# Second score products on 32-row tiles, two heads at a time, with float32 tasks and the start-up reordered

**Profiler page.** How to read it: one execution, slowest core, us unless ns; L and a number is a source line. 1 busy time by engine, 2 the same in 40 slices (tenths; PEclk the granted TensorE clock), 3 DMA queues, 4 the chain that set the end, 5 groups by cost and what they waited for, 6 DMA issues and landing times.

```text
span 483.1 us, 8148 instructions
## 1 busy us (share of the span) xinstructions
PE 425.8 (88%) x2908; PEld 297.0 (61%) x2908; DVE 372.0 (77%) x472; ACT 318.5 (66%) x482; POOL 140.8 (29%) x252
## 2 busy tenths in 40 slices
PE   4218799999899998999789899979999999999995
PEld 2105465556555555556456566857788888888883
DVE  6178877866777777678887337999788888888886
ACT  2403677767576675776657666886677777777773
POOL 6310234437627467167127650100000000000000
PEclk9655999999999999999989998999999999999999
DMA  7787235524465644555243165304354562222202
GB/s 248 209 246 165 65 107 132 178 71 128 111 192 149 211 103 143 182 148 156 81 154 117 59 179 219 115 18 111 113 175 174 190 195 94 89 87 87 88 1 90
DMA packets 43113, 64.96 MB, mean 134 GB/s; under 512 B 10064, under 2 KB 21728, under 8 KB 42880
## 3 DMA queue, kind: packets, MB, share of 16 engines
q1 hardware_dynamic: 41680, 63.62, 43.7%
q10 hardware_dynamic: 1392, 0.80, 0.6%
HBM read 47.49 MB, written 17.69 MB: 135 GB/s over the span
## 4 chain that ended last, share of the span: by engine, by line
PE 64%; DVE 26%; issue 4%; ACT 3%; DMA 0%; POOL 0%; ACTq 0%; DVEq 0%
PE banks L1217 16%; DVE maxes L778 14%; PE banks L1118 9%; PE banks L1132 9%; PE banks L1204 5%; PE banks L1206 5%; PE banks L1205 5%; PE banks L1102 5%; DVE k_pad L952 2%; DVE probs L948 2%; PE banks L1040 2%; PE banks L1033 2%; PE banks L1074 1%; PE banks L1052 1%; PE banks L1029 1%
## 5 line engine op out<-in xcount | busy, mean ns | idle before, releaser
L602 ACT ACTIVATE probs<-banks 128x512 f32<-128x512 f32 x256 | 137.7, 598 | 65.3 <-PE banks L1118 64.3
L778 DVE TENSOR_REDUCE maxes<-banks 128x4 f32<-128x2048 f32 x64 | 146.3, 2286 | 21.5 <-PE banks L1102 21.3
L1118 PE MATMUL banks<-q_shift,k_pad 128*128 128x256 f32 x512 | 100.1, 318 | 0.4 <-ACT probs L602 0.2
L1118 PEld LDWEIGHTS banks<-q_shift,k_pad 128*128 128x128 f32 x512 | 72.2, 194 | 30.5 <-issue 18.2
L948 DVE TENSOR_TENSOR probs<-probs,v_one 128x1024 f32<-128x1024 f32 x64 | 78.3, 1225 | 13.5 <-ACT probs L673 12.4
L679 ACT ACTIVATE k_pad<-probs 128x1024 fp32r<-128x1024 f32 x64 | 67.9, 1061 | 28.4 <-PE banks L1217 18.6
L952 DVE TENSOR_TENSOR k_pad<-probs,k_pad 128x1024 fp32r<-128x1024 f32 x64 | 78.9, 1233 | 8.3 <-ACT k_pad L679 2.8
L673 ACT ACTIVATE probs<-banks,b 128x1024 f32<-128x1024 f32 x64 | 71.4, 1117 | 18.9 <-PE banks L1206 18.8
L1132 PE MATMUL banks<-probs,v_one 128*32 128x256 f32 x1024 | 70.3, 393 | 0.0
L1217 PE MATMUL banks<-k_pad 128*128 128x512 f32 x192 | 49.6, 395 | 4.2 <-DVE k_pad L952 4.2
L1102 PE MATMUL banks<-k_pad,q_stack 32*128 32x512 f32 x256 | 34.5, 528 | 20.4 <-DVE maxes L778 18.3
(11 more groups left out here) (139 smaller groups left out, 492.2 us busy)
## 6 DMA issues: line engine op xcount, KB each, us to landing
v_one<-expert_weights SPq DMA_DIRECT2D x32, 512.0 KB, 3.8
k_pad<-k_rows SPq DMA_DIRECT2D x128, 64.0 KB, 2.1
k_rows<-k_hi SPq DMA_DIRECT2D x16, 256.0 KB, 3.2
q_stack<-q_rows SPq DMA_DIRECT2D x32, 128.0 KB, 2.8
w_raw<-in_experts SPq DMA_DIRECT2D x16, 256.0 KB, 3.7
k_pad<-w_kept SPq DMA_DIRECT2D x16, 256.0 KB, 5.0
w_kept<-w_hi SPq DMA_DIRECT2D x12, 256.0 KB, 3.4
w_kept<-w_lo SPq DMA_DIRECT2D x12, 256.0 KB, 3.7
```

The lines of the kernel that those rows point to most:

```text
L602: act.activation(probs[:, kt:kt + 2, i, :], bank_of("unit", u).rearrange("p (k q) -> p k q", k=2), ACT.Exp, scale=SCALE).then_inc(exp_done, 1)
L778: dve.tensor_reduce(maxes[:, b % 2, qt, g, :], sc, AX_X, ALU.max).then_inc(max_done, 1)
L1118: last = pe.matmul(bank[:, s * NQ:(s + 1) * NQ], k_pad[u // 8 % KBUFS][:, i, (kt + s) * P:(kt + s + 1) * P], q_shift[:, u // 16 % 2, g % 2 ...
```

**Old kernel.**

| what | value |
|---|---|
| time, median of 3 runs | 487.35 us (486.19 to 487.52) |
| profiled execution: its own time, its span | 484.92 us, 483.1 us |
| busy: TensorE / VectorE / ScalarE / GpSimd | 425.8 / 372.0 / 318.5 / 140.8 us |
| chain that ended last | PE 64%, DVE 26%, issue 4%, ACT 3% |
| TensorE in 100 to 150 us | 47.22 us busy, granted clock 1.00 |
| TensorE in 20 to 36 us | 4.46 us busy, granted clock 0.50 |

**Computes.**

```python
q = LN(x) @ Wq.T + bq;  k = ctx @ Wk.T + bk;  v = ctx @ Wv.T + bv
scores = einsum('bqhd,bkhd->bhqk', q, k) / sqrt(8)      # mask: all true in these inputs
x = x + tanh(g_xattn) * (softmax(scores) @ v @ Wo.T + bo)
probs = softmax(LN(x) @ router_w + router_b)            # top 4 of 16 experts
x = x + tanh(g_ffn) * sum_e(c_e * (gelu(LN(x) @ w1_e + b1_e) @ w2_e + b2_e))
```

**Modification.** A unit now multiplies only the 32 rows that hold its head. Two units of neighbouring heads are issued alternately, on two row tiles and into two banks, and both banks must be free before the first of the four matmuls. The small float32 tasks that VectorE reads (transposed heads, output projection, logits) go to the end of the block, behind the values; only the transposed maxima stay between the first two units and `scores`, as a matmul of float32r by an identity. VectorE runs one row maximum further ahead. At the start, `x`, the queries and their scratch go by batch and by group, VectorE normalises the first batch in place of GpSimd, the mask is loaded earlier, and batch 1's projections are issued between the first `scores`.

```diff
 ORDER (banks of the three in turn):
-            ORDER += [("unit", HG * k), ("unit", HG * k + 1), for_dve, ("unit", HG * k + 2), ("unit", HG * k + 3), for_act]
+            is_max = for_dve is not None and for_dve[0] == "max_t"
+            ORDER += [("unit", HG * k), ("unit", HG * k + 1), for_dve if is_max else None, ("unit", HG * k + 2),
+                      ("unit", HG * k + 3), for_act, None if is_max else for_dve]
 scores_t:
-                bank = next_bank("unit", u)
+                pair = [(u % HG, next_bank("unit", u)), (u % HG + 1, next_bank("unit", u + 1))]
                 for s in range(2):
-                    last = pe.matmul(bank[:, s * NQ:(s + 1) * NQ],
-                                     k_pad[u // 8 % KBUFS][:, i, (kt + s) * P:(kt + s + 1) * P],
-                                     q_shift[:, u // 16 % 2, g % 2, :], start=not masked, stop=not masked or s == 1)
-                last.then_inc(st_full, 1)
+                    for i, bank in pair:
+                        tile = slice(R * i, R * (i + 1))
+                        last = pe.matmul(bank[:, s * NQ:(s + 1) * NQ],
+                                         k_pad[u // 8 % KBUFS][tile, i, (kt + s) * P:(kt + s + 1) * P],
+                                         q_shift[tile, u // 16 % 2, g % 2, :], start=not masked, stop=not masked or s == 1)
+                        if s:
+                            last.then_inc(st_full, 1)
 transpose_max:
-                    last = pe.transpose(bank[:, q * P:(q + 1) * P], neg_m[:, m % 2, q, :], ident[:, :])
+                    last = pe.matmul(bank[:, q * P:(q + 1) * P], neg_m[:, m % 2, q, :], ident_r[:, :], start=True, stop=True)
 attention:
                 for n in range(LEAD - 1):
                     scores(n, masked)
+                    second_batch(n)          # project_k(1), bv_wide matmul and transpose_xn(1), project_q(1)
...
                     scores_t(HG * k, masked)
-                    scores_t(HG * k + 1, masked)
-                    if for_dve:              # heads_t, max_t, wo, logits
+                    if name == "max_t":
+                        transpose_max(at, next_bank(name, at))
                     if k + LEAD < B * BLOCKS:
                         scores(k + LEAD, masked)
                     scores_t(HG * k + 2, masked)
-                    scores_t(HG * k + 3, masked)
                     (values as before)
                     if for_act:
                         tasks[for_act[0]](for_act[1], next_bank(*for_act))
+                    if name.startswith("heads_t"):
+                        transpose_heads(at, int(name[-1]), next_bank(name, at))
+                    elif name in ("wo", "logits"):
+                        tasks[name](at, next_bank(name, at))
 VectorE, loop over k:
-                n = k + LEAD - 1
+                if task == "max_t":
+                    shift(at)
+                n = k + LEAD
                 if n < B * BLOCKS:
                     row_max(n)
 VectorE, statistics of the later rows of x: in one block before, over three blocks now
-                if b == 0 and kk == 1:
-                    x_statistics(slice(2 * QT, TT), 4 * QT + 11)
+                if b == 0 and 1 <= kk < 4:
+                    x_statistics(slice(2 * QT, TT), 2 * LN_FIRST, kk - 1)
 TensorE, ahead of the loop: batch 0 and the flag alone
             project_k(0, bank_of("k", 0))
-            project_v(0, bank_of("v", 0))
             transpose_xn(0, bank_of("xn_t", 0))
             project_q(0, bank_of("q", 0))
-            (project_k(1), the matmul with bv_wide, transpose_xn(1), project_q(1))
+            project_v(0, bank_of("v", 0))
             pe.matmul(banks[0:1, 7, 0:1], mask_sum[:, :], ones[:, :], start=True, stop=True).then_inc(flag_full, 1)
```

More of the change, by code:

```diff
@@ L48 @@
 KEPT = 257.0
+LN_FIRST = 2 * QT + 11
 LN_DVE = 2 * QT + 1
@@ L82, in build @@
         ident_b = sb("ident_b", [P, P], BF16)
+        ident_r = sb("ident_r", [P, P], F32R)
         notfirst = sb("notfirst", [P, TT * NEXP])
@@ L113, in build @@
         maxes = sb("maxes", [P, 2, QT, G, HG])
-        neg_m = sb("neg_m", [P, 2, QT, P])
+        neg_m = sb("neg_m", [P, 2, QT, P], F32R)
         out_g = sb("out_g", [P, G, NQ])
@@ L190, in bank_of @@
             return banks[:, early.get((task, b), late.get((task, b))), :]
-        ld_x0, ld_x, ld_w, ld_cols, ld_rows, ld_ident, ld_c, ld_mask, ld_rowsk = (sem(n) for n in (
-            "ld_x0", "ld_x", "ld_w", "ld_cols", "ld_rows", "ld_ident", "ld_c", "ld_mask", "ld_rowsk"))
+        ld_x0, ld_x1, ld_x, ld_w, ld_cols, ld_rows, ld_ident, ld_c, ld_mask, ld_rowsk = (sem(n) for n in (
+            "ld_x0", "ld_x1", "ld_x", "ld_w", "ld_cols", "ld_rows", "ld_ident", "ld_c", "ld_mask", "ld_rowsk"))
         ld_ctx = [sem(f"ld_ctx{n}") for n in range(3)]
@@ L199, in build @@
         ld_k = [sem(f"ld_k{s}") for s in range(KBUFS)]
-        ld_q = [sem("ld_q0"), sem("ld_q1")]
+        ld_q = [sem("ld_qa"), sem("ld_qb")]
+        ld_q0 = [sem(f"ld_q0_{g}") for g in range(G)]
         ld_exp = [sem("ld_exp0"), sem("ld_exp1")]
@@ L238, in wait, with query_rows, q_loads @@
                 eng.wait_ge(s, n)
+        def query_rows(b, at):
+            return q_rows[b % 2][:, 8 + 8 * at:16 + 8 * at, :].rearrange("h d n -> h (d n)")
+        def q_loads(b):
+            return b // 2 + b % 2
         @block.sync
@@ L245, in keys_to_scratch @@
                 sp.wait_ge(khi_ok, b + 1)
-                sp.wait_ge(klo_ok, b + 1)
-                for at, half in ((0, k_hi), (1, k_lo), (2, k_hi)):
+                for at, half in ((0, k_hi), (2, k_hi), (1, k_lo)):
+                    if half is k_lo:
+                        sp.wait_ge(klo_ok, b + 1)
                     sp.dma_start(kd[:, 8 + 8 * at:16 + 8 * at, :].rearrange("h d n -> h (d n)"),
@@ L251, in queries_to_scratch @@
             def queries_to_scratch(b):
-                qd = q_rows[b % 2]
                 sp.wait_ge(qhi_ok, b + 1)
                 sp.wait_ge(qlo_ok, b + 1)
-                if b >= 2:
-                    sp.wait_ge(ld_q[b % 2], 64 * (b // 2))
+                if b == 2:
+                    for g in range(G):
+                        sp.wait_ge(ld_q0[g], 16)
+                elif b > 2:
+                    sp.wait_ge(ld_q[b % 2], 64 * q_loads(b - 2))
                 for at, half in ((0, q_hi), (1, q_hi), (2, q_lo)):
-                    sp.dma_start(qd[:, 8 + 8 * at:16 + 8 * at, :].rearrange("h d n -> h (d n)"),
-                                 half[:, :].bitcast(F32)).then_inc(st_q, 16)
+                    sp.dma_start(query_rows(b, at), half[:, :].bitcast(F32)).then_inc(st_q, 16)
             def pad_keys(n):
@@ L277, in stack_queries, with stack_group @@
                     sp.wait_ge(qshift_ok, 2 * (b - 2) + 2)
-                for i in range(HG):
-                    src = q_rows[b % 2][HG * i:HG * (i + 1), :, :].rearrange("g r n -> r g n")
-                    sp.dma_start(q_stack[R * i:R * (i + 1), b % 2, :, :].bitcast(F32), src).then_inc(ld_q[b % 2], 16)
+                for g in range(G):
+                    stack_group(b, g)
+            def stack_group(b, g):
+                src = q_rows[b % 2].rearrange("(i g) r n -> g i r n", g=G)[g]
+                sp.dma_start(q_stack[:, b % 2, g, :].bitcast(F32), src).then_inc(ld_q[b % 2] if b else ld_q0[g], 16)
             def mask_q(b):
@@ L320, in load_halves, with first_rows @@
                     sp.dma_start(half.bitcast(F32), w_kept[e - WBUFS, k]).then_inc(ld_half[e % WSLOTS], 16)
+            def first_rows(n):
+                sp.dma_start(k_rows[n][:, 0:8, :].rearrange("h r n -> h (r n)"), t["sel"][:, 0:8 * NK]).then_inc(ld_rowsk, 16)
+                sp.dma_start(q_rows[n][:, 0:8, :].rearrange("h r n -> h (r n)"), t["sel"][:, 8 * NK:]).then_inc(ld_rowsk, 16)
             sp.dma_start(wqkvo[:, :, :], t["wqkvo"].rearrange("p (m f) -> p m f", m=4)).then_inc(ld_w, 16)
             context(0)
[L324 to L327, removed]
+            first_rows(0)
             sp.dma_start(mask_all, t["maskq"].rearrange("b q k -> (b q k)").rearrange("(p n) -> p n", p=P).bitcast(U16)).then_inc(
                 ld_mask, 16)
+            first_rows(1)
+            context(1)
             keys_to_scratch(0)
+            sp.wait_ge(qlo_ok, 1)
+            sp.dma_start(query_rows(0, 2), q_lo[:, :].bitcast(F32)).then_inc(st_q, 16)
             sp.wait_ge(ld_rowsk, 64)
             pad_keys(0)
-            stack_queries(0)
+            sp.wait_ge(st_q, 48)
+            stack_group(0, 0)
             for n in range(1, G):
                 pad_keys(n)
+                stack_group(0, n)
+            sp.dma_start(x_sb[:, 2 * QT:, :], t["x"][2 * NQ:, :].rearrange("(t p) f -> p t f", p=P)).then_inc(ld_x, 16)
             mask_q(0)
@@ L458, in ln_x @@
             def ln_x(b):
-                if b == 0:
-                    pool.wait_ge(ln_step[0], 4 * QT + 11)
+                if b == 1:
+                    pool.wait_ge(ln_step[0], 2 * LN_FIRST)
```

(175 more changed lines are left out.)

10 lines of the change are left out of this document (3 added, 7 removed).

**Effect.** Slower: a run takes 2.7% more time than it did.

The changed kernel took 502.17 us, the median of five runs (496.12 to 513.64), against 487.35 us before. The ratio is 1.027, with a 95% interval of 1.023 to 1.031: slower by 2.7%, where I had forecast 5% faster. The profiled execution took 513.64 us (span 511.8 us), the longest of the five; a second trace, of 502.87 us, close to the median, stands under the first experiment.

The account below looks back on a forecast made before the run. The prediction took TensorE's program order to set the attention's pace. From 487.35 us it took 22 us for the units and 4 us for the start, giving 461 us, with a range of 443 to 475.

Parts of the forecast that it names:

- The saving: Attention units: two units side by side take 0.51 us instead of 0.74, 29 us less for 128 pairs.
- 22 us: Attention units: three quarters of the estimated 29 us comes through, as waits of scores for maxima will grow.
- the sum: Whole kernel: 487.35 us less 22 in the attention and 4 at the start gives 461; experts unchanged.
- the engine that sets the pace: Attention: TensorE's program order sets the pace, busy 47.22 of 50 us between 100 and 150 us.
- The rival that I named: Attention: second pair waits for an exponential, 0.55 us idle in 64 blocks, 35 us, about 489 us; slower 0.06.
- 4 us for the start: Start: 3 us from a shorter way to the first scores, 1 us from spreading the statistics of x.

Follow-up runs that it names:

- the first experiment: The changed kernel run again with no edit, for a trace at its usual time: 502.15 us (491.36 to 504.11).

**Why the prediction was wrong.**

**Main cause.** The saving was real, but the change takes it back. It issues two units together and makes the pair wait for two free banks out of three, one of which is still being read by ScalarE. With the units back on 128 rows and all else of the change in place, issuing them one after another took 483.6 us and issuing them in pairs 495.3 us: 11.7 us for the pairing alone, at a granted clock of 1.00 (2.4 GHz) in the steady batches of both, 29.78 us a batch against 32.28. The waits stand in the trace: 42 times in 200 us TensorE waited for an exponential in pairs, never one by one. In the changed kernel this wait and the shorter products cancel: at the full clock a batch takes 30.50 us, against 30.81 before. What the pairs take with a fourth bank in the ring, no run shows.

That is why 22 us were not gained; it is not why 14.8 us were lost. Where the changed kernel is longer than the one before, its granted clock had fallen: in its trace of 502.87 us three batches of the same work took 30.50, 33.10 and 36.84 us at mean granted clocks of 1.00, 0.90 and 0.77. The two longer ones alone make 8.9 us, of 18.0 us between this trace and the one of the kernel before (spans of 501.1 and 483.1 us).

**The size of the saving was right.** I had put a pair at 0.51 us in place of 0.74, and 29 us over 128 pairs. The trace shows 0.50 us, and the units' busy time fell by 27 us (100.1 to 73.4). Per batch at full clock TensorE is busy 24.73 us instead of 28.55.

**The step that failed** was to count that three quarters of the units' saving, 22 us, would come through. Hardly anything came through: that batch takes 30.50 us against 30.81. And the sum had no term for the granted clock, as if it stayed at 1.00. I read TensorE as the engine that sets the pace because it was 47 of 50 us busy, and took the pace to follow its work. But with pairs a block is a relay: pair, exponential of its first unit, second pair, values, small task, its copy by ScalarE, next pair. Shortening the matmuls shortens one leg and lengthens the wait behind it: in that batch TensorE idles 5.8 us, against 2.3 before. The Trainium skill, "TensorEngine Tiling (Array Packing)", section PSUM Bottleneck, says that tiling speeds up TensorE but not what empties PSUM, which may become the bottleneck; this trace agrees, with 25.7 us of TensorE's idle time ahead of the units put down to the exponentials, which read the banks. Without the pairs the saving didn't show either: with units on 32 rows one after another the shortest of four executions took 484.1 us, with units on 128 rows one after another 479.5 us.

**The rival that I named was the mechanism of the lost saving, and I gave slower only 6%.** The prediction said that a pair needs both banks free and priced the wait at 0.55 us in each of 64 blocks, for 489 us in all. The changed kernel shows 0.46 us in a block. Up to the measured 502.2 us the rival lacked the clock, as the sum did. The dependency could be read from the diff and its price from two timeline rows; it belonged in the sum, not in a last sentence.

**What I had not priced: the clock.** With units on 32 rows, paired or not, the granted clock fell to the 1.2 GHz level again and again inside the attention (0.50 from 200 to 210 us in the changed kernel's trace); with units on 128 rows the traces show none between 90 and 230 us. Standing idle alone doesn't separate them: TensorE idled 4.0 of 32.28 us in the paired kernel on 128 rows, whose clock stayed at 1.00, and 1.9 of 30.46 us in the unpaired one on 32 rows, which had a fall. Adding matmuls to the pairs brought the clock back to 1.00 in most blocks, but at 517.1 us for more work than the wait could hide; with twice as many, TensorE was busy 40.84 of 40.90 us in a batch and the clock still fell in one of its blocks, to 0.71. Why 32 rows bring the falls stays open. The Trainium skill, "TensorE: Matmul & The Clock Gate", section "A second HAM failure mode: psum-queue depth-cycling", describes, of a bf16 kernel, a clock that goes back and forth because TensorE pauses briefly and often between groups of matmuls; the changed kernel's trace shows such a back and forth, from 1.00 to 0.55 and back, but the two kernels that idled 4.0 and 1.9 us show that the pauses aren't all of it here.

How much of the 14.8 us the clock makes in an execution without a trace is not shown. In pairs, 32 rows took 502.2 us and 128 rows 495.3; one after another 493.3 us and 483.6. But the first kernel of each comparison spreads widely (491.4 to 504.1 and 484.1 to 509.3 us), and its shortest runs lie below or level with the 128-row kernel's. Nor do the mean granted clocks of whole executions part the kernels: 0.931 to 0.952 in those of the changed kernel without a trace, 0.943 to 0.961 in the seven of the kernel before that were run beside it. What is safe: in the median the 32 rows brought no gain, although at full clock a paired batch is 1.8 us shorter with them (30.50 against 32.28).

**The start came out in total, not in its parts.** I had counted 4 us for the start (3 for the first scores, 1 for the statistics of `x`) and no price for the tasks moved behind the values. All of the change except the 32 rows and the pairs took 483.6 us against 488.5, which is 4.9 us less. In the changed kernel the first scores came 2.4 us earlier and the first units only 1.4. A steady batch takes about 1 us less (29.78 against 30.81), but the two executions traced, 485.1 and 484.9 us, are level, so how the 4.9 us divide is not shown. Nor did a run part the start, the moved tasks, the maximum further ahead and the float32r transposes from one another; that the total fits the 4 us is in part luck.

**What to carry to other kernels.**

When work that shares a ring of buffers is issued in groups, count the buffers that the group needs at once against those the consumer still holds; with three banks, two at a time leave one, and producer and consumer take turns. A busy share near 95% (47 of 50 us here) doesn't make an engine the pace: take its work away on paper and follow the next dependency before booking the gain. Where a trace shows both levels of the granted clock, price a change that thins TensorE's work at either level.

**What the runs showed of the hardware that was not expected.**

A matmul of 128 columns by a float32r identity isn't quick here: four in a row held TensorE 0.60 us, 0.15 us each, where I had estimated 0.06 from 256 columns in 0.115 us. The transposes of the maxima, turned from float32 into such matmuls by the change, show the same: two took 0.44 us in the changed kernel and 0.41 us before.

Matmuls on two row tiles of 32 ran side by side as those on four did: four of 256 columns on two tiles took 0.50 us, against 0.74 us on the whole array, and as short (0.51 us) where each unit was issued after the other and waited for its own bank alone.
